# Statistics, power and normalisation of x1 in two halves of two tiles, and a later place for a copy

**Profiler page.** How to read it: one execution, slowest core, us unless ns; L and a number is a source line. 1 busy time by engine, 2 the same in 40 slices (tenths; PEclk the granted TensorE clock), 3 DMA queues, 4 the chain that set the end, 5 groups by cost and what they waited for, 6 DMA issues and landing times.

```text
span 1494.7 us, 28866 instructions
## 1 busy us (share of the span) xinstructions
PE 1392.0 (93%) x10618; PEld 969.3 (65%) x10618; DVE 1073.5 (72%) x2272; ACT 819.4 (55%) x1656; POOL 461.9 (31%) x490
## 2 busy tenths in 40 slices
PE   4838799999999999999999999999999999998997
PEld 3524567676676767677676767677676767666665
DVE  3536668777787868777787868777787868776664
ACT  1235383756556483756556483756556483754542
POOL 1011241424142341424142341424243342423132
PEclk8958899999999999999999999999999999999999
DMA  9120202011010202011010202011010202010000
GB/s 274 50 62 8 50 6 53 19 32 39 21 48 12 61 5 53 18 33 40 21 48 11 62 6 52 19 33 39 19 51 10 62 5 53 19 32 19 2 16 14
DMA packets 70061, 55.05 MB, mean 37 GB/s; under 512 B 27456, under 2 KB 66688, under 8 KB 69920
## 3 DMA queue, kind: packets, MB, share of 16 engines
q1 hardware_dynamic: 52640, 38.81, 10.2%
q10 hardware_dynamic: 17280, 14.40, 3.6%
HBM read 23.84 MB, written 8.62 MB: 22 GB/s over the span
## 4 chain that ended last, share of the span: by engine, by line
PE 58%; DVE 19%; issue 11%; ACT 8%; POOL 2%; SPq 2%; DMA 1%; DVEq 0%; POOLq 0%; ACTq 0%
PE H L1080 21%; PE S L1080 16%; PE O L1080 6%; DVE h L1046 4%; PE DN L1080 3%; PE M L1080 3%; ACT probs L693 3%; DVE mx L928 3%; DVE acc L1062 3%; PE S L1210 2%; POOL hs L542 2%; DVE xn L987 1%; DVE stats L788 1%; ACT h L749 1%; DVE xn L944 1%
## 5 line engine op out<-in xcount | busy, mean ns | idle before, releaser
L542 POOL TENSOR_TENSOR hs<-h,hs 128x512 f16<-128x512 f32 x224 | 259.2, 1157 | 370.3 <-ACT hs L755 369.1
L1080 PE MATMUL H<-nx,w_n 128*128 128x512 f16 x1344 | 328.7, 380 | 7.2 <-DVE h L1046 7.2
L1080 PEld LDWEIGHTS H<-nx,w_n 128*128 128x128 f16 x1344 | 125.2, 98 | 132.5 <-DVE h L1046 17.1
L1046 DVE SCALAR_TENSOR_TENSOR h<-h,H 128x512 f32<-128x512 f32 x224 | 152.0, 679 | 76.1 <-ACT h L749 76.1
L755 ACT ACTIVATE hs<-h 128x512 f16<-128x512 f32 x224 | 140.8, 628 | 107.6 <-DVE h L1046 105.9
L928 DVE TENSOR_REDUCE mx<-S 128x4 f32<-128x480 f32 x256 | 155.2, 648 | 58.3 <-PE S L1210 58.1
L1080 PE MATMUL H<-wt,vw 121*128 121x256 f16 x1344 | 183.7, 272 | 0.0
L1080 PEld LDWEIGHTS H<-wt,vw 121*128 121x128 f16 x1344 | 130.8, 97 | 64.5 <-issue 0.5
L1080 PE MATMUL S<-w_ev,ct 128*120 128x512 f16 (+1 forms) x768 | 161.3, 356 | 3.8 <-DVE vw L967 0.3
L693 ACT ACTIVATE probs<-S 120x512 f32<-120x512 f32 x256 | 143.3, 594 | 30.1 <-PE S L1232 29.9
L708 ACT ACTIVATE vw<-S 120x512 f16<-120x512 f32 (+1 forms) x128 | 69.7, 545 | 159.4 <-PE S L1080 158.3
(11 more groups left out here) (247 smaller groups left out, 2115.5 us busy)
## 6 DMA issues: line engine op xcount, KB each, us to landing
qst<-feat SPq DMA_DIRECT2D x192, 64.0 KB, 2.0
xin<-in_x ACTq DMA_DIRECT2D x16, 512.0 KB, 4.4
out<-x1k SPq DMA_DIRECT2D x16, 512.0 KB, 2.9
kst<-kvx SPq DMA_DIRECT2D x384, 15.0 KB, 1.8
cin<-in_ctx ACTq DMA_DIRECT2D x16, 240.0 KB, 4.9
probs<-in_L_xcond_e_w SPq DMA_DIRECT2D x6, 512.0 KB, 8.8
hs<-in_L_xcond_e_w SPq DMA_DIRECT2D x4, 512.0 KB, 10.8
qst<-mth SPq DMA_DIRECT2D x16, 128.0 KB, 3.0
```

The source lines that it names most:

```text
L542: nc.gpsimd.tensor_tensor(hs[:, 1, m, :], h32[:, m % 2, :], hs[:, 0, m, :], ALU.subtract).then_inc(g_hl, 1)
L1046: nc.vector.scalar_tensor_tensor(h32[:, m % 2, :], h32[:, m % 2, :], 1.0, HB[m % 2][:, :], ALU.add, ALU.mult)\
L1080: mm = nc.tensor.matmul(bank, lhsT, rhs, start=first and n == 0, stop=last and n == len(pairs) - 1)
```

**Starting point.**

| | before |
|---|---|
| time, median of 3 runs | 1496.58 us (1495.86 to 1499.5) |
| time of the profiled execution | 1496.51 us |
| span of the profiled execution | 1494.7 us |
| TensorE matmul busy | 1392.0 us (93%) |
| VectorE busy | 1073.5 us (72%) |
| ScalarE busy | 819.4 us (55%) |
| GpSimd busy | 461.9 us (31%) |
| mean granted TensorE clock | 0.972 |

**Task.**

```python
# first block
q = (ada_ln(x) @ Wq + bq);  k, v = split(ada_ln(ctx) @ Wkv + bkv)
x1 = x + (softmax(q @ k.T / sqrt(16)) @ v) @ Wp + bp
# second block
nx = (x1 - mean(x1)) * rsqrt(var(x1) + 1e-5) * ln_gamma + ln_beta
weights = softmax(nx @ Wq2 @ (ctx @ Wk2).T * 256 ** -0.5)
evidence = weights @ (ctx @ Wv2)
combined = concat([nx, evidence, anchor])
h = silu(combined @ e_w1 + e_b1)                 # three experts
routed = sum(softmax(combined @ router_W + router_b) * (h @ e_w2 + e_b2))
g = sigmoid(silu(combined @ gate_w1 + gate_b1) @ gate_w2 + gate_b2)
out = x1 + g * (routed @ out_w + out_b)
```

**Modification.** The statistics and their aggregation, the power and the normalisation are each done for two tiles at a time. The normalisation of the first two tiles stands ahead of the residue of value product 3; that of the last two stays behind product 5. Each half has its own fence, its own pair of GpSimd instructions and its own counts of the semaphores. The copy of `x1` moves from behind hidden unit 12 to behind the last value products and their normalisation (`nrm` 3).

```diff
-            hidden_unit(("hh", 12), ("hl", 12), "keep")
+            hidden_unit(("hh", 12), ("hl", 12))
...
-            add(*split[0], *vw[0], *split[1], ("nrm", 2), *vw[1], ("pvn", 3), ("pvd", 3), ("nrm", 3), *vw[2], ("wp", 0),
+            add(*split[0], *vw[0], *split[1], ("nrm", 2), *vw[1], ("pvn", 3), ("pvd", 3), ("nrm", 3))
+            add("keep", at=-1)
+            add(*vw[2], ("wp", 0),
                 *split[2], *split[3], ("x1", 0), ("ln2s", 0))
             add(("l2", 0), at=-1)
-            add(*vw[3], ("wp", 1), ("x1", 1), ("ln2s", 1), *vw[4], *vw[5], "ln2x", *vw[6], *vw[7], "tr2")
+            add(*vw[3][:2], ("ln2x", 0), vw[3][2], ("wp", 1), ("x1", 1), ("ln2s", 1), *vw[4], *vw[5], ("ln2x", 1), *vw[6], *vw[7], "tr2")
...
             def power2(j, b):
-                if b == 0:
-                    return
-                due(pool, d_mv2, j, TT, TT)
-                due(pool, g_rs2, j - 1, 1, 1)
-                nc.gpsimd.tensor_tensor(vtmp2[:, :], mv2[:, :, 1], epsilon[:, 0:TT], ALU.add).then_inc(g_ve2, 1)
...
+                tiles = slice(2 * b, 2 * b + 2)
+                due(pool, d_mv2, j, TT, tiles.stop)
+                due(pool, g_rs2, j - 1, 2, b + 1)
+                nc.gpsimd.tensor_tensor(vtmp2[:, tiles], mv2[:, tiles, 1], epsilon[:, tiles], ALU.add).then_inc(g_ve2, 1)
+                due(pool, g_ve2, j, 2, b + 1)
+                due(pool, d_xn2, j - 1, TT, tiles.stop)
+                nc.gpsimd.tensor_tensor(rstd2[:, tiles], vtmp2[:, tiles], neghalf[:, tiles], ALU.pow).then_inc(g_rs2, 1)
...
-                if b == 0:
-                    return
                 due(dve, d_xn2, j - 1, TT, TT)
-                due(dve, d_st2, j, TT + 1, TT)
+                due(dve, d_st2, j, TT + 2, 3 * b + 2)
                 nc.vector.memset(fence[:, :], 0.0).then_inc(d_st2, 1)
-                for t in range(TT):
+                for t in (2 * b, 2 * b + 1):
                     nc.vector.bn_aggr(mv2[:, t, :], stats2[:, t, :]).then_inc(d_mv2, 1)
 
-            def norm2(j, u):
-                due(dve, g_rs2, j, 1, 1)
+            def norm2(j, b):
+                due(dve, g_rs2, j, 2, b + 1)
                 due(dve, pe_tr1, following(j), KD, KD)
-                for t in range(TT):
+                for t in (2 * b, 2 * b + 1):
```

More of the change, by code:

```diff
@@ L528, in power2 @@
             def power2(j, b):
-                if b == 0:
-                    return
-                due(pool, d_mv2, j, TT, TT)
-                due(pool, g_rs2, j - 1, 1, 1)
-                nc.gpsimd.tensor_tensor(vtmp2[:, :], mv2[:, :, 1], epsilon[:, 0:TT], ALU.add).then_inc(g_ve2, 1)
-                due(pool, g_ve2, j, 1, 1)
-                due(pool, d_xn2, j - 1, TT, TT)
-                nc.gpsimd.tensor_tensor(rstd2[:, :], vtmp2[:, :], neghalf[:, 0:TT], ALU.pow).then_inc(g_rs2, 1)
+                tiles = slice(2 * b, 2 * b + 2)
[5 more added lines that the diff above has]
+                nc.gpsimd.tensor_tensor(rstd2[:, tiles], vtmp2[:, tiles], neghalf[:, tiles], ALU.pow).then_inc(g_rs2, 1)
             def h_lo(j, m):
```

**After the run.** Change in run time: -0.42%.

The changed kernel takes 1491.49 us (median of 6 runs, 1489.49 to 1492.83) against 1497.37 us before (median of 6). The ratio is 0.9958 with a 95% interval of 0.9946 to 0.9971, so it is faster by 0.42%, about 6 us, less than half a microsecond in each turn.

The account below looks back on a forecast made before the run. The prediction took TensorE, busy for 93% of the span, to set the time, so only its stalls could be won. 0.28 + 0.12 = 0.4 us in 15 turns, 6 us, gave 1490.6 us, range 1484.5 to 1497.0.

Parts of the forecast that it names:

- The normalised tile comes about 0.68 us sooner: Ahead of TensorE's transposes: with two tiles normalised earlier, the whole normalised tile is ready some 0.68 us sooner each turn.
- only 0.28 us is won: At TensorE's second-layer products: they wait for residues needing ScalarE's copies, so the turn gains about 0.28 us.
- the one thing in the way: Last two value products' residues, ending near 914.1 instead of 914.38, were the limit named for the second-layer products.
- The sum: Both gains per turn: 0.28 + 0.12 = 0.4 us, times 15 turns, 6 us, giving 1490.6 us.
- The copy's old place: ScalarE between exponentials: moving the copy gains 0.1 to 0.2 us a turn, not 0.4, as a score product limits.
- The copy is free at its new place: ScalarE behind the last value products: it idles there for 1.8 us, so the copy costs nothing.
- The way to slower: VectorE waits for the first half's late power, starting x1's second half 0.3 us later: about 1501 us; slower 0.10.
- The two terms: Gains per turn: 0.28 us at the second-layer products from earlier residues, 0.12 us from moving the copy of x1.

**Why the prediction was right, and where it was off.**

The measured cause: TensorE bounds the kernel (its matmuls are busy for 93% of the span), and the change shortens its turn by 0.43 us, of 84.13, at two places that do not touch each other. With the normalisation in halves and the copy of x1 left at its old place the turn is 0.25 us shorter (1493.43 us against 1497.52), with the copy moved alone 0.16 us (1494.53 us).

- **The normalised tile comes about 0.68 us sooner.** It came 0.64 us sooner, counted from the start of the fifth product of context and value weights in the turn, and TensorE's transposes no longer wait for it. Half of the normalisation runs where VectorE had idled for a copy by ScalarE (1.87 us).
- **Of that only 0.28 us is won, since TensorE's next products wait for the residues of the value products, and these for ScalarE's copies.** This held: those products, the second layer of the experts, start 0.27 us sooner, and their weight load waits 0.45 us for the last residue.
- **That this residue is the one thing in the way.** The forecast named no other, and there is a second limit almost at the same place. With the wait for the last residue put off until its bank is written, the products started 0.32 us sooner, and the scores behind them then waited 0.31 us for VectorE's residue of the normalised tile: 1491.74 us, no gain. The sum did not suffer, as by the rows both limits hang on the same residues: VectorE's step right behind them, for which ScalarE waits, starts 0.28 us sooner than before, and the residue of the normalised tile 0.27 us. That link is read from rows; no run changed it.
- **The copy's old place costs 0.1 to 0.2 us, not the 0.4 us of the wait, because the second exponential behind the copy needs a score product that ends no sooner.** The reason held: with the copy gone, ScalarE waits 0.33 us for TensorE ahead of that exponential. The term was put at 0.12 us and measured 0.16.
- **The copy is free at its new place.** With all but 32 columns of it left out it took 0.22 us instead of 1.05, and the kernel still took 1492.00 us, with a turn of 83.69 us.
- **The way to slower, a late power for the first half, did not come.** VectorE does wait for that power, 1.09 us, as the forecast feared. But the power of two tiles took 0.70 us where four took 1.01, and VectorE was through in time: the second half of x1 still found it waiting, by 0.31 us, where it was 0.46 before.
- **The sum.** 0.4 us in 15 turns, 6 us, was forecast; 0.43 us in 15 turns would be 6.4, and the medians differ by 5.9. The two terms were off in opposite directions (0.28 for 0.27, 0.12 for 0.16), and the sum counted all turns alike, while in the profiled executions the first one was 1.4 us shorter and the last one lost about 1.0 us, as is told below. So that the forecast of 1490.6 us came within 0.9 us of the measured 1491.49 is in part luck.

**What to carry to other kernels.**

When an early result removes a wait, look at once for what the same engine waits for next: here 0.64 us of earlier data gave 0.27 us, because another input of the following products was due then, and a third limit, which by the rows hangs on that same input, stood within 0.1 us of it. An instruction in a full stretch of an engine costs what the chain behind it loses: here 0.16 us, not its own 1.04 us and not the 0.4 us of the wait that a profile shows next to it. To compare two kernels turn by turn, take the starts of one instruction in successive turns; that told 0.2 us of 84 apart where whole runs spread over 3 us.

**What the runs showed of the hardware that was not expected.**

**A shorter turn with as much matmul waiting.** TensorE's matmul wait for exponentials, 5.7 us in 15 turns at a score product, became 7.8 us at a value product, while the copy's move made the turns shorter. The waits of the weight loads tell it better. From 200 to 1400 us, of the kernel before (what waited, releaser: us, times, longest us):

```profile
PEld S L1232 <- issue: 24.3, 59, 0.4
PEld S L1232 <- ACT probs L693: 16.5, 33, 0.7
...
PEld S L1080 <- ACT probs L693: 5.4, 15, 0.5
```

And of the changed kernel:

```profile
PEld S L1231 <- issue: 18.5, 45, 0.4
...
PEld S L1231 <- ACT probs L694: 13.2, 32, 0.7
...
PEld S L1079 <- ACT probs L694: 11.4, 15, 0.8
```

They sum to 46.2 us before and 43.1 us after, 3.1 us less, about 0.2 us a turn, near the 0.16 us that the move alone gave. One wait grew, but a gap of about 0.4 us at another score product went with it, since two score products now follow each other without a break. The Trainium skill, in "Perfetto Trace Analysis", section "Identifying the Most-Contended Engine", says that matmul busy time is a poor measure of how close a kernel is to its limit, because matmuls are pipelined, and points to the busy share of the weight loads. The busy times of the two profiled executions agree: the same 10618 recorded matmuls show 1392.0 us before and 1388.5 after, at a mean granted clock of 0.972 and 0.973, though the change takes none of them away; their weight loads show 969.3 and 969.9 us. The rows above are of waits, and there, too, the matmuls' rows alone would mislead.

**The first and the last turn.** From the first turn's transposes to the second's it took 80.16 us before and 78.74 after, and over the six profiled executions 78.1 to 83.2: 78.1 to 79.1 in the four with the halves, 83.2 with the copy moved alone. With the copy moved alone the granted clock over that stretch was 0.88, in the other five 0.94 to 0.96: the longest turn goes with the lowest clock; with one profiled execution of each kernel, what the change itself does there stays open. In the last turn TensorE idles 3.73 us for a DMA, before and after alike. What follows runs at a lower granted clock, and not for the same time. Windows of the kernel before (us, TensorE busy and matmuls, granted clock, DMA share, GB/s), the idle stretch and the two behind it:

```profile
1376.80:1380.40 3.60, 0.00 (x0) 1.00 0.27 36
1380.40:1384.40 4.00, 3.44 (x13) 0.65 0.00 0
1384.40:1388.40 4.00, 4.00 (x34) 0.92 0.02 4
```

And of the changed kernel:

```profile
1370.80:1374.40 3.60, 0.00 (x0) 0.95 0.27 36
1374.40:1378.40 4.00, 3.62 (x12) 0.50 0.00 0
1378.40:1382.40 4.00, 4.00 (x27) 0.69 0.02 4
```

0.50 is the lower level, 1.2 GHz, held for the whole stretch. From the first score product behind the wait to the first product of probabilities and values it took 5.79 us before (1380.49 to 1386.28) and 6.79 us after (1374.52 to 1381.31), so in this profiled execution the last turn gave 1.0 us back. With the copy left at its old place it took 5.99 us, with the copy moved alone 5.69, with the wait for the last residue put off 6.91 and with nearly all of the copy left out 6.76. The idle time is nearly the same in all six (3.73 to 3.75 us), so it does not explain the difference. The three kernels with both parts of the change are the slower ones here (6.76 to 6.91 us against 5.69 to 5.99), but with one profiled execution of each, whether the change causes it was not tested.
